# Mixture-of-experts superblocks: gathers of superblock 2 split around a transpose, VectorE's copies and tables in another order, softmax ended later

### What does this kernel compute?

```python
h = tokenizer(x)                      # then concatenated with txt: [2, 288, 192]
h = h + attention_block(layernorm(h))
xt = layernorm(h).reshape(-1, 192)
scores = softmax(xt @ gate_w.T)
topk_w, topk_idx = top_k(scores, 2)
topk_w = topk_w / (topk_w.sum(-1) + 1e-20)
h1 = gelu(xt @ W1[e] + b1[e])         # 192 -> 512
h2 = gelu(h1 @ W2[e] + b2[e])         # 512 -> 512
z  = h2 @ W3[e] + b3[e]               # 512 -> 64
y  = z @ Wl[e] + bl[e]                # 64 -> 192
h = h + sum over the two experts of topk_w * y
```

### What does the change do?

GpSimd spreads the owners of superblock 2 ahead of its wait for the second gathers. VectorE makes the one-hot slots of superblock 2 right after those of superblock 1; it copies the turned h1 of superblock 1 between the two halves of that superblock's W2; it makes the answer tables for the first choice before superblock 2's W2 copies and for the second choice after them; the W3 copy of superblock 1 comes after superblock 2's W2 copies, and the softmax's end later still. The first turn of VectorE's loop is written out. `by` and `sc` share a tile, so that the later softmax keeps its scores. TensorE runs the gathers of superblock 2 in two parts, one on each side of the transposes of h1, and sums the answer numbers in two parts. The SP queue's program is unchanged.

```diff
--- before.py
+++ after.py
@@ -179,7 +179,7 @@
         fc1_b = sb("fc1_b", [128, 6]); fc2_bc = before_blocks("fc2_bc", [TC, D])
         lnw = sb("lnw", [DH, 4, 2])
 
-        sc = routing("sc", [TC, NC, E + 2]); sm = sb("sm", [TC, NC]); top = routing("top", [TC, NC, 8])
+        by_room = sb("by_room", [SLOTS, NC * (E + 2)]); by = by_room[:, 0:D]; sc = by_room[0:TC, :].rearrange("p (c e) -> p c e", c=NC); sm = sb("sm", [TC, NC]); top = routing("top", [TC, NC, 8])
         topi = routing("topi", [TC, NC, 8]).bitcast(U32); tw = sb("tw", [TC, NC, 2])
         tws = sb("tws", [TC, NC]); oneh = routing("oneh", [TC, NC * E]).bitcast(BF16).rearrange("p (k c e) -> p k c e", k=2, c=NC)
         sel = routing("sel", [TC, (NC + 1) * E // 2]).bitcast(BF16).rearrange("p (c e) -> p c e", c=NC + 1)
@@ -205,7 +205,7 @@
         zero = early("zero", [SLOTS, D])
 
         bx = sb("bx", [SLOTS, D]); bxT = sb("bxT", [128, 3, SLOTS]); bz = sb("bz", [SLOTS, BOT])
-        bzT = sb("bzT", [BOT + 1, SLOTS]); by = sb("by", [SLOTS, D])
+        bzT = sb("bzT", [BOT + 1, SLOTS])
         bh1 = sb("bh1", [SLOTS, 4, 128]); bh2 = norm_room[:, 0:EHID].rearrange("s (k p) -> s k p", k=4)
         bh1T, bh2T = (an_room[:, i * EHID:(i + 1) * EHID].rearrange("p (k s) -> p k s", k=4) for i in range(2))
         eb_bf = sb("eb_bf", [3 * E, BIASES], BF16); own = sb("own", [3 * E, LANES, GROUP], BF16)
@@ -535,10 +535,10 @@
             pool.wait_ge(s_own_c, 1)
             scatter_tokens(range(NC - 2, NC))
             nb = blocks(pool)
+            spread_owners(2, LANES)
             pool.wait_ge(s_xt, 2)
             pool.wait_ge(s_slot2, 1)
             fetch_wl(1, 0)
-            spread_owners(2, LANES)
             spread_owners(3, 2 * LANES)
             fetch_wl(2, LANES)
             pool.wait_ge(s_ansc, 1)
@@ -850,14 +850,7 @@
                                              op0=ALU.is_equal, op1=ALU.add).then_inc(s_hs, 1)
 
             find_slots(0)
-            dve.wait_ge(s_ex, 1)
-            link(dve.tensor_reduce(sm[:, :], sc[:, :, 0:E], AX_X, ALU.add))
-            link(dve.reciprocal(sm[:, :], sm[:, :]))
-            link(dve.tensor_tensor(tw[:, :, :], sc[:, :, E:], sm[:, :].unsqueeze(2).to_broadcast([TC, NC, 2]), ALU.mult))
-            link(dve.tensor_tensor(tws[:, :], tw[:, :, 0], tw[:, :, 1], ALU.add))
-            link(dve.tensor_scalar(tws[:, :], tws[:, :], 1e-20, None, ALU.add))
-            link(dve.reciprocal(tws[:, :], tws[:, :]))
-            dve.tensor_tensor(tw[:, :, :], tw[:, :, :], tws[:, :].unsqueeze(2).to_broadcast([TC, NC, 2]), ALU.mult)
+            find_slots(1)
 
             def copy_turned(dst, src, done):
                 for g in range(2):
@@ -906,20 +899,15 @@
 
             dve.nop(nofuse=True).then_inc(s_w3c, 1)
             dve.nop(nofuse=True).then_inc(s_w2b, 1)
-            nb, most = blocks(dve), blocks_but(dve, 1)
             found = slots(mybir.EngineType.DVE, 0, 2 * LANES)
             await_weights(dve, weights_number(dve, 0))
             fetch_w2(found, None, 0, s_w2d)
+            copy_h1(1)
             fetch_w2(found, None, 1, s_w2b)
-            find_slots(1)
             dve.wait_ge(s_b3, 1)
             dve.tensor_copy(b3_of[:, :], bank[5][0:BOT, 0:TC])
-            copy_h1(1)
             ring_slot(slot_of[0:1, 1, 0:TC], bank[6][0:1, NUMBER * TC:(NUMBER + 1) * TC], WBUF_2, lap_2)
             dve.nop(nofuse=True).then_inc(s_slot2, 1)
-            dve.wait_ge(s_xt, 2)
-            fetch_w3(slots(mybir.EngineType.DVE, 0, LANES, 1))
-            number = weights_number(dve, LANES)
             dve.tensor_scalar(lo_d[:, :, :], dest[:, :, :], SLOTS - 1, None, ALU.bitwise_and)
             link(dve.tensor_scalar(hi_d[:, :, :], dest[:, :, :], SLOTS.bit_length() - 1, None, ALU.logical_shift_right))
             dve.tensor_copy(lo_b[:, :, :], lo_d[:, :, :])
@@ -929,24 +917,49 @@
                 last = dve.tensor_tensor(in_sb[:, k, :, :], slot_no[:, 0:NSB].unsqueeze(1).to_broadcast([TC, NC, NSB]),
                                          hi_b[:, :, k:k + 1].to_broadcast([TC, NC, NSB]), ALU.is_equal)
             link(last)
-            dve.wait_ge(s_sc, 16 * 2 * NC)
-            for k in range(2):
+
+            def find_answers(k):
                 dve.tensor_scalar(of_token[k][:, :, 0, :], in_sb[:, k, :, :], part[0:TC, 0:1], None, ALU.mult)
                 dve.tensor_tensor(of_token[k][:, :, 1, :], in_sb[:, k, :, :], group_no[:, k, :].unsqueeze(2).to_broadcast([TC, NC, NSB]), ALU.mult)
                 dve.tensor_copy(of_token[k][:, :, 2, :], in_sb[:, k, :, :])
                 dve.tensor_tensor(at_slot[k], slot_no[:, :].unsqueeze(1).to_broadcast([TC, NC, SLOTS]),
                                   lo_b[:, :, k:k + 1].to_broadcast([TC, NC, SLOTS]), ALU.is_equal).then_inc(s_at, 1)
-            await_weights(dve, number)
+
+            find_answers(0)
+            await_weights(dve, weights_number(dve, LANES))
             fetch_w2(found[LANES:], 1, 0, s_w2d)
             fetch_w2(found[LANES:], 1, 1, s_w2b)
+            dve.wait_ge(s_xt, 2)
+            fetch_w3(slots(mybir.EngineType.DVE, 0, LANES, 1))
             dve.wait_ge(s_ans, 1)
+            copy_h2(1)
+            copy_h1(2)
+            dve.wait_ge(s_sc, 16 * 2 * NC)
+            find_answers(1)
+            found = slots(mybir.EngineType.DVE, 2 * LANES, LANES)
+            dve.wait_ge(s_ans, 2)
             summed = bank[7][:, 0:3 * NSB].rearrange("s (t n) -> s t n", t=3)
             link(dve.tensor_copy(answer_f[:, :], summed[:, 0, :]))
             link(dve.scalar_tensor_tensor(out=answer_f[:, :], in0=summed[:, 1, :], scalar=float(TC), in1=answer_f[:, :], op0=ALU.mult, op1=ALU.add))
             link(dve.scalar_tensor_tensor(out=answer_f[:, :], in0=summed[:, 2, :], scalar=trash[:, 0:1], in1=answer_f[:, :], op0=ALU.mult, op1=ALU.subtract))
             link(dve.tensor_scalar(answer_f[:, :], answer_f[:, :], trash[:, 0:1], None, ALU.subtract))
             dve.tensor_scalar(answer_of[:, :], answer_f[:, :], -1.0, None, ALU.mult).then_inc(s_ansc, 1)
-            with dve.Fori(0, nb - 2) as b:
+            copy_z(1)
+            dve.wait_ge(s_ex, 1)
+            link(dve.tensor_reduce(sm[:, :], sc[:, :, 0:E], AX_X, ALU.add))
+            link(dve.reciprocal(sm[:, :], sm[:, :]))
+            link(dve.tensor_tensor(tw[:, :, :], sc[:, :, E:], sm[:, :].unsqueeze(2).to_broadcast([TC, NC, 2]), ALU.mult))
+            link(dve.tensor_tensor(tws[:, :], tw[:, :, 0], tw[:, :, 1], ALU.add))
+            link(dve.tensor_scalar(tws[:, :], tws[:, :], 1e-20, None, ALU.add))
+            link(dve.reciprocal(tws[:, :], tws[:, :]))
+            dve.tensor_tensor(tw[:, :, :], tw[:, :, :], tws[:, :].unsqueeze(2).to_broadcast([TC, NC, 2]), ALU.mult)
+            fetch_w3(slots(mybir.EngineType.DVE, LANES, LANES, 1))
+            copy_zT(1, 0)
+            await_weights(dve, weights_number(dve, 2 * LANES))
+            fetch_w2(found, 2, 0, s_w2d)
+            fetch_w2(found, 2, 1, s_w2b)
+            nb, most = blocks(dve), blocks_but(dve, 1)
+            with dve.Fori(1, nb - 2) as b:
                 b1 = dve.snap(b + 1)
                 after = dve.snap(b + 2)
                 at = dve.snap(b1 * LANES)
@@ -1508,14 +1521,13 @@
 
                 return x[:, k * 128:min(D, (k + 1) * 128)]
 
-            def gather_block(i, to):
-                for k in range(2):
-                    for c in range(NC):
-                        if k == 0:
-                            pe.wait_ge(s_hs, i * NC + c + 1)
-                        ins = pe.matmul(to[0:(128, EMB)[k], k * SLOTS:(k + 1) * SLOTS], rows_of(norm[:, c, :], k),
-                                        hot_slot[:, c, i * SLOTS:(i + 1) * SLOTS], start=(c == 0), stop=(c == NC - 1))
-                ins.then_inc(s_xt, 1)
+            def gather_columns(i, k, to):
+                for c in range(NC):
+                    if k == 0:
+                        pe.wait_ge(s_hs, i * NC + c + 1)
+                    ins = pe.matmul(to[0:(128, EMB)[k], k * SLOTS:(k + 1) * SLOTS], rows_of(norm[:, c, :], k),
+                                    hot_slot[:, c, i * SLOTS:(i + 1) * SLOTS], start=(c == 0), stop=(c == NC - 1))
+                return ins
 
             def turn_block(loads):
                 pe.wait_ge(s_xl, loads * 16)
@@ -1607,38 +1619,44 @@
             keep_warm(12, 3)
             pe.wait_ge(s_own_c, 1)
             pe.matmul(bank[5][0:BOT, 0:TC], eb_bf[:, B3_AT:B1_AT], owner_T[:, :], start=True, stop=True).then_inc(s_b3, 1)
-            gather_block(0, bank[4])
+            gather_columns(0, 0, bank[4])
+            gather_columns(0, 1, bank[4]).then_inc(s_xt, 1)
             pe.wait_ge(s_sched, 1)
             nb = blocks(pe)
             w1_block(1)
+            gather_columns(1, 0, bank[7])
             turn_hidden(1, bh1, s_h1, bank[2], s_t1)
-            gather_block(1, bank[7])
+            gather_columns(1, 1, bank[7]).then_inc(s_xt, 1)
             add_b2(1)
             w2_half(1, 0)
```

(24 more changed lines are left out.)

### What does the profiler show before the change?

The page is one execution under the profiler, slowest core; times in us unless marked ns, Lnnn a source line. Parts: engine busy times, 40 slices in busy tenths (PEclk is TensorE's granted clock), DMA queues, the critical chain, the costliest instruction groups (busy, mean ns, idle before and its releaser), DMA issues.

```text
span 305.3 us, 7862 instructions
## 1 busy us (share of the span) xinstructions
PE 245.9 (81%) x2184; PEld 146.5 (48%) x2184; DVE 189.0 (62%) x558; ACT 144.8 (47%) x302; POOL 122.2 (40%) x218
## 2 busy tenths in 40 slices
PE   1898999998999947419959999999999399689710
PEld 1766777757887936406422444433444144144200
DVE  5799536774433379572575777878777437538305
ACT  2558612433234030326262877778783548485100
POOL 8999105000087813730200554453345113524410
PEclk9999999996799975955796999999999779979965
DMA  2244507999789700215747889789789798792015
GB/s 25 16 114 116 148 2 242 353 353 335 254 267 334 254 0 21 59 39 194 243 160 280 281 280 344 255 275 330 233 301 304 247 341 277 252 315 85 15 53 147
DMA packets 35670, 62.15 MB, mean 204 GB/s; under 512 B 9921, under 2 KB 26481, under 8 KB 31553
## 3 DMA queue, kind: packets, MB, share of 16 engines
q1 hardware_dynamic: 30240, 55.06, 54.6%
q0 software_dynamic: 2912, 5.14, 6.0%
q10 hardware_dynamic: 2496, 1.72, 1.9%
HBM read 57.23 MB, written 4.67 MB: 203 GB/s over the span
## 4 chain that ended last, share of the span: by engine, by line
PE 34%; SPq 28%; DVE 14%; issue 12%; ACT 4%; another core or an unknown queue 3%; DMA 2%; ACTq 1%; DVEq 0%; POOL 0%; POOLq 0%
SPq L347 8%; SPq L309 6%; PE bank L1395 4%; PE bank L1404 4%; SPq L314 3%; DVE arena L613 3%; SPq L311 3%; DVE arena L609 3%; SPq L313 3%; SPq L307 2%; SPq L315 2%; PE bank L1568 2%; PE bank L1235 2%; PE bank L1355 2%
## 5 line engine op out<-in xcount | busy, mean ns | idle before, releaser
L878 DVE COPY arena<-arena 128x1024 f32 x84 | 55.6, 730 | 8.7 <-SPq L344 5.2
L1568 PE MATMUL bank<-arena,an_room 128*32 128x512 f32 x448 | 56.1, 621 | 0.0
L1139 ACT COPY arena<-arena 128x768 f32 x56 | 43.8, 833 | 23.6 <-SPq L344 15.6
L515 POOL COPY arena<-ring 65x192 f32 x56 | 31.9, 609 | 57.2 <-PE bank L1600 41.8
L864 DVE COPY an_room<-bank 128x256 f32<-128x256 f32 x56 | 20.9, 419 | 26.0 <-PE bank L1550 24.2
L1539 PE MATMUL bank<-arena,bxT 128*32 128x512 f32 x112 | 17.1, 685 | 19.9 <-ACT bxT L1117 10.3
L453 POOL TENSOR_TENSOR r<-var_e,minus_half 96x1 f32<-96x1 f32 (+2 forms) x12 | 7.7, 644 | 49.0 <-DVE var_e L627 46.1
L527 POOL DMA_INDIRECT expert_answers<-by,answer_no x14 | 13.8, 984 | 28.1 <-ACT by L1159 27.3
L1262 PE MATMUL bank<-arena 128*128 128x192 f32 x84 | 20.3, 374 | 4.7 <-ACT arena L1010 2.4
L1568 PEld LDWEIGHTS bank<-arena,an_room 128*32 128x32 f32 x448 | 12.2, 112 | 23.8 <-issue 22.3
L1262 PEld LDWEIGHTS bank<-arena 128*128 128x128 f32 x84 | 14.9, 210 | 8.7 <-ACT arena L1010 3.0
(11 more groups left out here) (302 smaller groups left out, 480.2 us busy)
## 6 DMA issues: line engine op xcount, KB each, us to landing
arena<-in_L_ffn_W_dram SPq DMA_DIRECT2D x32, 1024.0 KB
arena<-in_L_ffn_W_dram SPq DMA_DIRECT2D x32, 256.0 KB
arena<-in_L_ffn_W_dram SPq DMA_DIRECT2D x64, 64.0 KB
ring<-in_L_ffn_W_dram SPq DMA_DIRECT2D x32, 128.0 KB
expert_rows<-arena SPq DMA_DIRECT2D x1, 1920.0 KB, 8.2
ring<-in_L_ffn_Wl_dram SPq DMA_DIRECT2D x32, 48.0 KB
bx<-expert_rows ACTq DMA_DIRECT2D x13, 96.0 KB
arena<-in_L_attn_fc_w_dram POOLq DMA_DIRECT2D x2, 576.0 KB, 5.3
```

The costliest lines, as they stand in the source:

```text
L515: ins = pool.tensor_copy(work_wl[:, j, :], ring_2[0:BOT + 1, bass.ds(found[j], 1), WL_AT:WL_AT + D].rearrange("p o f -> p (o f)"))
L878: return dve.tensor_copy(work_w2[:, j, 2 * g:2 * g + 2, :].rearrange("p k f -> p (k f)"), ring[:, bass.ds(found[j], 1), W2_AT + g * 1024:W ...
L1139: return act.copy(work_w1[:, j, :], ring[:, bass.ds(found[j], 1), W1_AT:W2_AT].rearrange("p o f -> p (o f)"))
L1568: ins = pe.matmul(bank[1][lane(j), :], bh1T[:, k, lane(j)], work_w2[:, j, k, :], start=False, stop=(k == 3))
```

### What were the times without the change?

| | |
|---|---|
| median of 3 runs | 305.69 us (302.79 to 310.01) |
| the profiled execution's own time | 307.1 us |
| its span in the profile | 305.3 us |
| mean granted TensorE clock | 0.884 |
| PE / DVE / ACT / POOL busy, of the span | 81% / 62% / 47% / 40% |
| DMA | 62.15 MB, mean 204 GB/s |
| chain that ended last | PE 34%, SPq 28%, DVE 14%, issue 12% |

### What was expected?

The prediction took the SP queue's stream of expert loads, with a fixed tail, to bound the kernel from about 150 us. Two gates slipping together (8.4 and 7.3 us later) gave 305.7 + 7.8 = 313.5 us, range 306 to 318.

### Did it help?

The kernel now needs 2.3% more time.

The changed kernel takes 314.14 us (median of 10 runs, 309.46 to 315.09), the kernel before 306.38 us beside it (302.79 to 310.01). The ratio is 1.0233, with a 95% interval of 1.0162 to 1.0305: slower, by 7.8 us of the medians; whether by more than 2% the interval leaves open. The profiled execution took 313.8 us, with a span of 312.0 us and a granted clock of 0.891.

What follows compares the result with a forecast made beforehand.

Steps and rivals of the forecast that it cites:

- What bounds the kernel: From about 150 us the SP queue's expert load stream bounds; a fixed tail follows, so moving its start moves the end.
- The first gate: Freeing of superblock 1's W2, before load 10: opens near 146.9 us instead of 138.5, 8.4 later.
- The second gate: GpSimd's Wl copy of superblock 1, after VectorE's W3 copy, which ends near 156 us instead of 148.8, 7.3 later.
- Both gates slip together: Start of the load stream: both gates open later, adding 7.8 us to 305.7, giving 313.5 us.
- What is gained lies off the path: 0.7 us of TensorE's gap, a 1.6 us softmax end, superblock 2's W2 some 2 us sooner: off the loads' path.
- The way to no slowdown: ScalarE's 10.76 us wait shrinks, superblock 1 starts up to 8 us sooner: 306 us; chance of within 2% 0.33.

Runs made afterwards that it cites:

- first profile of before: The kernel before, unchanged, as first profiled, before the follow-up runs; median 306.4 us.
- second profile of before: The kernel before, unchanged, profiled again and timed against itself: 306.22 us (4 runs) against 307.96 us (7 runs) beside it; no ratio can be given.

### Why was the prediction right, and where its terms were off?

The prediction was 313.5 us (306 to 318), 7.8 above the 305.7 us of the kernel before; measured were 314.1 against 306.4, a ratio of 1.023 (1.016 to 1.031). The main cause of the slowdown is that two copies of VectorE's, which free the experts' ring, moved behind waits and work that do not need to precede them, so that the SP queue starts the stream of expert loads later: the third load after the routing (load 12 of 0 to 31) was issued 41.2 us after the routing's end in the changed kernel, and 33.9 with only these two copies put back, where the kernel took 306.6 us.

- **What bounds the kernel.** It was said that the stream of loads sets the end, with a fixed tail behind it. It held: counted from the end of the routing, the last load moved by 4.6 us against the first profile of before and by 6.7 against its second, and the end followed it by 36.8 to 37.1 us in all three. In 138 to 150 us the DMA engines fell from 255 to 41 GB/s while TensorE, VectorE and ScalarE ran more instructions than before. The Trainium skill, DMA: Bandwidth & Descriptors, says in its section "Anatomy of one DMA — SWDGE (gpsimd) path", which is on the DMAs that GpSimd issues, that any semaphore wait happens on the issuing sequencer and that the DMA engines only consume their queues; the trace of the SP queue here agrees, with a DMA share of 0.04 in 140 to 148 us, at the end of the queue's wait of 16.5 us for VectorE.
- **The first gate.** This is the freeing of superblock 1's W2, which load 10 waits for. Said: 8.4 us later, because the copy of the transposed h1 now parts the two W2 halves. On the clock of the profile it was 8.3 later (147.02 against 138.76), but 1.7 of that is a later routing, ahead of all changed code; the change's own part is 6.5 us. The mis-sized term is the half of TensorE's gathers ahead of the transpose: it was priced at 2.8 us, half of the 5.52 us that the profile of before shows at the half clock, and the h1 copy was to end 2.1 us later for it. In the changed kernel's profile that half took 1.60 us; the transpose started some 0.7 us later behind its input than before, but itself took 0.60 us instead of 1.09, and the h1 copy ended 0.2 us later, counted from the routing. The price of 2.8 us was not wrong for every execution: in the profiles of the changed kernel with the h1 copy or the W3 copy alone put back, that half took 2.6 us.
- **The second gate.** This is the freeing of Wl by GpSimd, which follows VectorE's W3 copy and which the W3 and Wl parts of load 11 wait for. Said: 7.3 us later, as the W3 copy comes after tables and the next superblock's W2. From the end of the routing the W3 part of load 11 was issued 4.3 us later than in the first profile of before and 7.4 later than in the second. The size was right for an execution whose gathers run at the full clock; in the profile it was counted from, the W3 copy had waited for gathers of 5.52 us instead of 2.96.
- **Both gates slip together.** This step carried the sum; its 7.8 us lie between the 8.4 and the 7.3, with no working given. What the prediction did not say is that in the changed kernel each gate by itself holds back nearly all of the stream. With the h1 copy alone put back behind both W2 halves the kernel took 312.8 us, with the W3 copy alone put back ahead of the tables 313.4, with both 306.6. It is not so in every kernel: in the kernel before, with only the h1 copy moved between the W2 halves, the time was 309.8 us and the last load came 3.7 us later, about half of the whole. Counted from the routing, load 10 was issued 2.0 us earlier there than in the changed kernel with the W3 copy alone put back, as no gathers stand ahead of the transpose; the rest of the difference is not explained.
- **What is gained lies off the path.** A filled gap of TensorE's, the later end of the softmax and superblock 2's W2 copies, 2.7 us sooner in the changed kernel, were said to bring nothing. With both copies put back and all of that kept, the kernel took 306.6 us, no faster than before (ratio 1.0105, 1.0016 to 1.0195).
- **The way to no slowdown.** ScalarE's wait of 10.76 us ahead of its copy of the block was to shrink. It was 10.74 us. What ends it is not explained here.

That 7.8 us were forecast and 7.8 measured is in part luck: the first gate was over-sized by 1.9 us, the second was counted from a late row, and the profile's routing came 1.7 us late. What was not shown is whether the split gathers or the split tables cost something small of their own. The ratio with both copies put back leaves 0.2 to 2%; the traces speak against it, as the last load then came 148.0 us after the routing and 148.3 in the second profile of before, with tails of 36.9 and 36.8 us. But the kernel before, timed beside itself, gave medians of 306.22 and 307.96 us, and one of its executions took 300.26 us, which nothing here explains, so a difference of half a per cent is not to be read here.

### What carries over to other kernels?

Where an in-order load queue waits for ring slots, list for each engine the instruction that frees a slot, and ask of every reordering what now stands ahead of it; a wait put between two halves of a copy delays the release of the whole. If two such releases slip, undoing one can show almost nothing: undo both before judging either. Take the rows of two executions before counting in single microseconds, above all where TensorE's clock was at its lower level in one of them.

### What did the runs show of the hardware?

- The granted clock of TensorE in the same stretch of the same code, 141 to 148 us of the kernel before, was 0.50 in one execution and 1.00 in another: its two levels, 1.2 and 2.4 GHz. In both TensorE had stood still for over 10 us and then done the W1 matmuls at the lower level (1.94 us for 8). 24 passes of gathers took 5.52 us and 2.96 us.
- The queue's own issuing is close to the stream's rate. In the kernel before two loads of seven DMAs each take 8.9 us of issuing, and the register loads and bookkeeping behind a pair took 2.9 to 4.0 us in the first four, so that pairs began at 154.98, 167.35, 178.71 and 191.57 us, with no recorded wait for a free slot. The Trainium skill, Perfetto Trace Analysis, section "What 'DMA-bound' means", counts the issuing sequencer among the things that can bound a kernel; here it and the data lie near each other, with a DMA share of 0.85 in 160 to 262 us. Which of them would bind with the other made faster was not tried.
- ScalarE's wait ahead of its first copy of superblock 1 was 10.73 to 10.78 us in six of the seven profiles and 11.04 in the other, the second of the kernel before, whatever stood in VectorE's program. The profile names no engine of this core as what ended it, and no run isolated it.
